# Label sums on TensorE, gated residuals in token order, and V of the second graph attention spread by SBUF-to-SBUF transfers

## The edit

The label sums become twelve products of a constant matrix with the labels (turned on the host, converted by ScalarE), accumulated in PSUM during the start; five VectorE operations, and copies by ScalarE, make the edge biases of all chunks from them. The output projection and the first MLP's down projection put tokens on the partitions; their biases enter as a product with ones, and the gates are multiplied in from a token-ordered table that 32 transfers fill. V of the second graph attention is spread by 64 transfers on SyncE's queue. Loads are reordered, and so are the stage orders of all four engines.

```diff
@@ loads, SyncE's queue
-            sp.dma_start(adjs[:, :, :], adj.rearrange("(t p) e -> p t e", p=P)).then_inc(ld_adj, 16)
+            sp.dma_start(w1s[:, 0:W1AT["wq"]], w1[:, 0:W1AT["wq"]]).then_inc(ld_wc, 16)
+            sp.dma_start(wblk[:, :, :].rearrange("p g k -> p (g k)"), wblk_d).then_inc(ld_wblk, 16)
+            for g, n in enumerate(GROUPS):
+                sp.dma_start(adjs[g][0:NL * n, :], adjT[g, 0:NL * n, :]).then_inc(ld_adj[g], 16)
...
             sp.dma_start(selT[:, :], selT_d).then_inc(ld_selT, 16)
...
+            sp.wait_ge(gates_done, 1)
+            for b in range(B):
+                sp.dma_start(gates[S * (b % BT):S * (b % BT) + S, b // BT, :],
+                             gaten[b:b + 1, :].unsqueeze(1).to_broadcast([1, S, 2 * D])).then_inc(ld_gates, 16)
+
+            for c in CH:
+                if c == 0:
+                    sp.wait_ge(zeroed, 1 + NC)
+                sp.wait_ge(v_in[c], 3)
+                for b4 in range(BT):
+                    for r in range(R):
+                        sp.dma_start(*value_block(2, c, b4, r)).then_inc(vb_dma[c], 16)
@@ spreading V
-            return eng.tensor_copy(vb[buf(a)][c][S * r:S * r + S, :, b4, :, DH * r:DH * r + DH],
-                                   src[:, :, :, DH * r:DH * r + DH])
+            return (vb[buf(a)][c][S * r:S * r + S, b4, :, :, DH * r:DH * r + DH],
+                    src[:, :, :, DH * r:DH * r + DH])
@@ values, TensorE
-                    pe.wait_ge(vb_pool[c], BT * R * (a + 1))
+                    if a < 2:
+                        pe.wait_ge(vb_pool[c], BT * R * (a + 1))
+                    else:
+                        pe.wait_ge(vb_dma[c], 16 * BT * R)
@@ start, ScalarE
+            for g, n in enumerate(GROUPS):
+                act.wait_ge(ld_adj[g], 16)
+                act.activation(adjf[g][0:NL * n, :], adjs[g][0:NL * n, :], ACT.Copy).then_inc(adj_float, 1)
@@ start, TensorE
-            keep_clock(a_lo[3], 4)
...
+            for g, n in enumerate(GROUPS):
+                pe.wait_ge(adj_float, g + 1)
+                for c in CH:
+                    even = S * (1 - c % 2)
+                    last = pe.matmul(edge_sum[c // 2], wblk[0:NL * n, g, even:even + P],
+                                     adjf[g][0:NL * n, CW * c:CW * c + CW],
+                                     start=(g == 0 and c % 2 == 0), stop=(g == len(GROUPS) - 1 and c % 2 == 1))
+            last.then_inc(edge_mm, 1)
...
-            keep_clock(b_lo[3], 6)
@@ edge_bias, VectorE (parts 0 to 4 for each chunk before)
-                        dve.tensor_tensor(wlab[:, :, :], lab,
-                                          wbb[:, 0:NL].unsqueeze(1).to_broadcast([P, T * S, NL]), ALU.mult))
-                    at[c]["edges"] = step(dve.tensor_reduce(e, lab, AX.X, ALU.add))
-                    at[c]["ebias"] = step(dve.tensor_reduce(eb, wlab[:, :, :], AX.X, ALU.add))
...
+                        dve.tensor_scalar(noedge[:, half, :], edge_sum[half][2 * S:P, :], 0.0, NEG,
+                                          ALU.is_le, ALU.mult))
...
+                    dve.transpose(edges[:, 0, :, :].rearrange("p b s -> p (b s)"),
+                                  edges[:, 1, :, :].rearrange("p b s -> p (b s)")).then_inc(edge_in, 1)
@@ edge, ScalarE
+                    for b2 in range(2):
+                        for j2 in range(2):
+                            at = S * (2 * j2 + b2)
+                            last = act.activation(edgeb[i][at:at + S, :, :, :], src[:, :, :, b2, :], ACT.Copy)
@@ gate and residual, VectorE
-                dve.scalar_tensor_tensor(out=xm[c][:, :].rearrange("p (b s) -> p b s", s=S),
-                                         in0=b_lo[c].rearrange("p (b s) -> p b s", s=S),
-                                         scalar=colof(name), in1=g, op0=ALU.add, op1=ALU.mult)\
-                    .then_inc(side[c], 1)
+                at[c]["gated"] = step(
+                    dve.tensor_tensor(xm[c][:, :].rearrange("p (t d) -> p t d", d=D),
+                                      b_lo[c].rearrange("p (t d) -> p t d", d=D),
+                                      gates[:, T * c:T * c + T, D * m:D * m + D], ALU.mult))
+
+            def add_gated(c):
+                dve.wait_ge(dve_step, at[c]["gated"])
+                dve.tensor_tensor(xres[c][:, :, :], xm[c][:, :].rearrange("p (t d) -> p t d", d=D),
+                                  xres[c][:, :, :], ALU.add).then_inc(x_ready[c], 1)
@@ bias and down projection, TensorE
+            def bias_rows(dst, k):
+
+                pe.matmul(dst.rearrange("p (t d) -> p t d", d=D), onesb[:, :],
+                          biasb[:, k, :].unsqueeze(1).to_broadcast([PARTS * B, T, D]), start=True, stop=False)
...
+                if i == 0:
+                    bias_rows(b_lo[c], m + 1)
+                for t in range(T):
+                    last = pe.matmul(b_lo[c][:, P * t:P * t + P], hid[c][:, i, P * t:P * t + P],
+                                     w("w2", i), start=False, stop=((i, t) == (MLP - 1, T - 1)))
-                elif name in ("res0", "res1"):
-                    pe.wait_ge(side[c], side_at["gate" + name[-1]])
-                    turn(a_lo[c], lambda t: xm[c][:, P * t:P * t + P], c).then_inc(turned[c], 1)
@@ GpSimd: left out
-                    pool.tensor_tensor(xres[c][:, :, :], xres[c][:, :, :],
-                                       rowb[:, 3, :].unsqueeze(1).to_broadcast([P, T, D]), ALU.add)\
-                        .then_inc(pool_add[c], 1)
```

More of the change, by code:

```diff
@@ L43 @@
 NL = 11
+KG = 11
+GROUPS = (KG, KG, S - 2 * KG)
 VW = R * DH + R
@@ L81 @@
             *_parts("stats3", 2), ("apply3", 0), *_parts("mod3", 2), ("res3", 0)],
-    "pool": [("rstd0", 0), *_parts("v0", 4), ("rstd1", 0), *_parts("v1", 4), *_parts("v2", 4), ("ysum", 0), ("ysum", 1), ("rstd2", 0), ("rstd3", 0), ("b2", 0)],
+    "pool": [("rstd0", 0), *_parts("v0", 4), ("rstd1", 0), *_parts("v1", 4), ("ysum", 0), ("ysum", 1), ("rstd2", 0), ("rstd3", 0)],
 }
[L86 to L89, removed]
+SHARED = {"act": [("last", 0), ("films", 0), *_parts("selT", PARTS), *_parts("zero", NC), *_parts("edge", NC)],
+          "dve": [*_parts("edge", 5), ("qself", 0)],
+          "pool": [*_parts("bias", PARTS), ("bout", 0), ("bvp", 0), *_parts("flags", NC)]}
 TURNS = {
[9 rows of a table removed]
+    "pe": "0123010001 1130033213 1222330200 2033010113 1321230120 0203020100 0211011010 0311000123 3300122110 "
+            "3202102222 3312331221 0321110232 0033202023 2331122033 0030023322 2111212313 0132230223 3210110133 "
+            "0133322221 2031112133 0330020102 2223000122 0111223111 3333113333",
+    "act": "ssssss000s 1113330222 0003313011 213212s230 0020s101s1 10s0003100 20233s22s3 1021110023 0122231122 "
+            "2033300303 2321212113 3322322111 0103333022 2113133000 2202211113 333",
+    "dve": "sss0010212 10s10033s3 12130s3301 2002321113 2013233020 2200001133 0001112121 3311030233 0222323201 "
+            "1210000202 3321300120 0002311122 2003210303 2320301122 0202110331 2213332321 2201320130 1212310303 "
+            "0130212321 0202023230 1212120103 1213123231 3313131131 33032313",
+    "pool": "s01ss30200 0133123131 202213s2s0 000ssss012 1212320331 2033122131 30213",
 }
@@ L135, with build @@
 MEMBERS = BT * (NT - 1)
-def build(nc, x, cond, condT, adj, cols, w1, w2, w3, consts, selT_d, rows, wb, out):
+def build(nc, x, cond, condT, adjT, wblk_d, cols, w1, w2, w3, consts, selT_d, rows, brows, out):
     ctx = ExitStack()
@@ L194, in build @@
         siluc = sb("siluc", [P, B])
-        mods = sb("mods", [P, 6, B])
+        mods = sb("mods", [P, 4, B])
+        gaterow = sb("gaterow", [B, 2 * D])
+        gaten = sb("gaten", [B, 2 * D])
+        gates = sb("gates", [P, NT, 2 * D])
+        brow = sb("brow", [1, 3 * D])
+        biasb = sb("biasb", [PARTS * B, 3, D], BF16)
+        onesb = sb("onesb", [PARTS * B, P], BF16)
         films = sb("films", [P, 4, B])
@@ L220, in build @@
         kx = [per_chunk("kx0_", [P, CB, R, S]), per_chunk("kx1_", [P, CB, R, NONGT])]
-        vb = [per_chunk(f"vb{a}_", [P, T, BT, J, VW]) for a in range(2)]
+        vb = [per_chunk(f"vb{a}_", [P, BT, T, J, VW]) for a in range(2)]
         pr = per_chunk("pr", [P, PAIRS, G, R, S])
         pr2 = per_chunk("pr2", [P, PAIRS, G, R, S])
+        adjf = [pr2[g][:, :, :, :, :].rearrange("p i g r k -> p (i g r k)") for g in range(len(GROUPS))]
+        adjs = [pr2[g][:, :, :, :, :].bitcast(I32).rearrange("p i g r k -> p (i g r k)") for g in range(len(GROUPS))]
+        brest = pr2[3][0:1, :, :, :, :].rearrange("k i g r s -> k i (g r s)")[:, :, 0:3 * D]
         mx = per_chunk("mx", [P, PAIRS, G * R])
@@ L262, in build @@
              "x_ready", "var_done", "xn_done", "xm_done", "v_in", "sub_done", "y_done", "side",
-             "rstd_done", "vb_pool", "pool_add", "stored"))
-        turned_at = _ordinals("mask", "x0", "gate0", "x1", "gate1", "self", "x2", "x3")
+             "vb_pool", "vb_dma", "pool_did"))
```

(134 more changed lines are left out.)

192 lines of the change are left out of this document (91 added, 101 removed), and 9 rows, old and new, of the table TURNS.

## What the kernel has to compute

```python
# _L1_cond_ref (B=32, S=32, H=128, 16 heads of 8)
x = x + g_msa[:, None, :] * (y @ Wo + bo)
xm2 = _modulate(_ln(x), sh_mlp, sc_mlp)
h = jax.nn.gelu(xm2 @ W1 + b1, approximate=False)
x = x + g_mlp[:, None, :] * (h @ W2 + b2)

# _L2_cond_ref; adj is 32 x 32 x 32 x 11 int32, exp_v is v
output = self_feat
for d in range(2):
    A = adj_f if d == 0 else jnp.swapaxes(adj_f, 1, 2)
    A = A[:, :, :NONGT, :]
    cond = A.sum(-1)
    vb = A @ w_bias + b_bias
    output = output + _gat_attention(self_feat, cond, vb, Wq[d], bq[d], Wk[d], bk[d], Wout[d], bout[d])
return exp_v + jax.nn.relu(output)

# _gat_attention, its softmax and products
aff = jnp.where(mask, aff, NEG) + label_bias[:, :, None, :]
w = jax.nn.softmax(aff, axis=-1)
out_t = jnp.einsum('bnhm,bmf->bnhf', w, kv)

# _L3_cond_ref, its last step
h = jax.nn.gelu(h @ mlp_w1 + mlp_b1, approximate=False) @ mlp_w2 + mlp_b2
return x_in + h
```

## Where the time went without the edit

| | before |
|---|---|
| median of 3 runs | 160.08 us (159.47 to 161.41) |
| the profiled execution, its own time | 159.94 us |
| its span in the profile | 158.2 us |
| TensorE products busy | 133.6 us (84%) |
| VectorE busy | 128.0 us (81%) |
| ScalarE busy | 99.8 us (63%) |
| GpSimd busy | 79.1 us (50%) |
| chain that ended last | VectorE 38%, TensorE 33%, GpSimd 19%, issue 7%; GpSimd's copies of V (L289) alone 17% |
| VectorE's work on the edge biases (7 groups, L572 to L593) | 3.5 + 3.5 + 3.5 + 3.9 + 1.2 + 1.0 + 0.7 = 17.3 us busy |
| 32 transposes of the normed tokens (L876) | 7.1 us busy |

### Profiler output for the unedited kernel

The page is one execution under the profiler, slowest core; times in us unless marked ns, Lnnn a source line. Parts: engine busy times, 40 slices in busy tenths (PEclk is TensorE's granted clock), DMA queues, the critical chain, the costliest instruction groups (busy, mean ns, idle before and its releaser), DMA issues.

```text
span 158.2 us, 5534 instructions
## 1 busy us (share of the span) xinstructions
PE 133.6 (84%) x2190; PEld 105.1 (66%) x2190; DVE 128.0 (81%) x439; ACT 99.8 (63%) x210; POOL 79.1 (50%) x260
## 2 busy tenths in 40 slices
PE   7999589888975999997999997794699448989992
PEld 4888448666544777775878785573487337669891
DVE  0478898999999999997556947998998999699711
ACT  3593699999688948756799897671254200374340
POOL 3075325878845202483658878888854131202800
PEclk9999956999999999999999999999659985899999
DMA  4999400000000000000000000000000000000004
GB/s 139 305 404 300 177 6 2 6 0 4 4 0 4 0 0 6 0 0 4 0 6 0 4 4 4 4 2 4 6 4 2 4 0 0 0 2 4 0 0 133
DMA packets 4634, 6.11 MB, mean 39 GB/s; under 512 B 704, under 2 KB 3936, under 8 KB 4480
## 3 DMA queue, kind: packets, MB, share of 16 engines
q1 hardware_dynamic: 3872, 5.47, 10.3%
q10 hardware_dynamic: 736, 0.30, 0.7%
HBM read 5.24 MB, written 0.52 MB: 36 GB/s over the span
## 4 chain that ended last, share of the span: by engine, by line
DVE 38%; PE 33%; POOL 19%; issue 7%; ACT 1%; POOLq 0%; DVEq 0%
POOL vb L289 17%; PE bank L883 6%; PE bank L1027 5%; PE bank L942 4%; PE bank L1014 3%; DVE pr L727 3%; DVE st L644 3%; DVE mx L723 3%; PE bank L987 2%; PE bank L952 2%; DVE edgeb L590 2%; DVE y L747 2%; PE bank L944 2%; PE bank L893 2%; DVE xm L682 2%
## 5 line engine op out<-in xcount | busy, mean ns | idle before, releaser
L289 POOL COPY vb<-vS 32x64 f32<-32x64 f32 x192 | 50.3, 262 | 17.5 <-DVE vS L691 6.3
L369 POOL TENSOR_TENSOR rstd<-var,half 128x2 f32<-128x2 f32 x16 | 11.6, 725 | 40.9 <-DVE var L652 20.4
L473 ACT ACTIVATE kx<-bank,kbias,cst 128x160 f32<-128x160 f32 (+1 forms) x48 | 21.0, 531 | 0.0
L987 PE MATMUL bank<-cst,pr 128*128 128x128 f32 x96 | 16.0, 304 | 3.6 <-ACT pr L483 3.3
L483 ACT ACTIVATE pr<-pr 128x320 f32<-128x320 f32 (+1 forms) x24 | 12.0, 520 | 9.3 <-DVE pr L727 9.2
L493 ACT ACTIVATE pr<-bank,col 128x256 f32<-128x256 f32 x32 | 13.2, 475 | 5.7 <-PE bank L1014 5.7
L987 PEld LDWEIGHTS bank<-cst,pr 128*128 128x128 f32 x96 | 11.7, 154 | 6.6 <-ACT pr L483 4.4
L487 ACT ACTIVATE kx<-bank 128x512 f32<-128x512 f32 x24 | 14.0, 598 | 3.0 <-PE bank L987 3.0
L463 ACT ACTIVATE qT<-bank,bqs 128x256 f32<-128x256 f32 x16 | 7.7, 479 | 12.8 <-PE bank L944 12.7
L974 PE MATMUL bank<-kx,qT 32*32 32x80 f32 (+1 forms) x768 | 12.9, 249 | 3.1 <-issue 1.3
L974 PEld LDWEIGHTS bank<-kx,qT 32*32 32x32 f32 x768 | 9.2, 104 | 6.1 <-issue 4.7
(11 more groups left out here) (168 smaller groups left out, 327.0 us busy)
## 6 DMA issues: line engine op xcount, KB each, us to landing
adjs<-in_adj SPq DMA_DIRECT2D x1, 1408.0 KB, 11.5
w3s<-in_w SPq DMA_DIRECT2D x1, 1024.0 KB, 7.5
w1s<-in_w SPq DMA_DIRECT2D x1, 768.0 KB, 8.7
w2s<-in_w SPq DMA_DIRECT2D x1, 512.0 KB, 9.1
out<-xres SPq DMA_DIRECT2D x4, 128.0 KB, 2.0
w1s<-in_w SPq DMA_DIRECT2D x1, 384.0 KB, 5.4
xin<-in_x SPq DMA_DIRECT2D x2, 128.0 KB, 2.8
xin<-in_x ACTq DMA_DIRECT2D x2, 128.0 KB, 3.1
```

What stands on the lines that cost most here:

```text
L289: return eng.tensor_copy(vb[buf(a)][c][S * r:S * r + S, :, b4, :, DH * r:DH * r + DH], src[:, :, :, DH * r:DH * r + DH])
L369: pool.tensor_tensor(rstd[c][:, :], var[c][:, :], half[:, :], ALU.pow).then_inc(rstd_done[c], 1)
L473: last = act.activation(kx[i][c][:, :, r, 0:kn], b_hi[c][:, 0:CB * kn].rearrange("p (b k) -> p b k", k=kn), ACT.Identity, bias=kbias[:, a, ...
L987: last = pe.transpose(bank[c][i][:, P * g:P * g + P], w[c][:, i, g, :, :].rearrange("p r k -> p (r k)"), ident)
```

## Expected

VectorE and TensorE were taken to bound 40 to 70 us, GpSimd, TensorE and VectorE 80 to 112, with TensorE the wall after relief. Sum: 160 - 6 - 5 + 1 = 150 us, range 143 to 161.

## On the chip

The edit cost 6.6% of the run time.

| | before | after |
|---|---|---|
| median | 159.78 us (4 runs, 158.81 to 161.41) | 170.03 us (4 runs, 169.23 to 170.61) |
| ratio to before | | 1.066, 95% interval 1.0584 to 1.0736 |
| span of the profiled execution | 158.2 us | 167.4 us |
| VectorE busy | 128.0 us | 115.4 us |
| GpSimd busy | 79.1 us | 63.2 us |

What follows compares the result with a forecast made beforehand.

Steps and rivals of the forecast that it cites:

- a start that holds twelve label products and a 1.4 MB load: At the kernel's start, ahead of the mask: label products and load were put at a loss of 1 us.
- an issue at 0.43 us: On the queue of V transfers: 64 issues at about 0.43 us take 28 us, from about 78 to 106 us.
- The way to the other side: V transfers at 0.9 us each: last V at 136 instead of 117 us, kernel about 168; chance of slower 0.13.
- GpSimd's relief: Between 80 and 112 us: GpSimd loses 64 of 192 V copies, 16.8 us, and 4 additions; 5 us taken from this stretch.
- VectorE's relief: From 40 to 70 us: VectorE loses about 14 us of edge-bias work; 6 us taken from this stretch.
- both reliefs: VectorE and GpSimd relieved in the two stretches, 40 to 70 and 80 to 112 us: 11 us won.
- the wall behind VectorE: Once VectorE and GpSimd are relieved, TensorE at about nine tenths becomes the wall.
- The down projection in products of 128 columns: First MLP on TensorE: 8.4 us in products of 256 columns would become about 7.6 us, as the second already takes.

## Afterwards

### Why the prediction was wrong

It forecast 150 us; the kernel takes 170. The largest single cause of the slowdown is the load of the labels near the head of the load queue, about half of the 10 us lost. The main cause for the missing gain is the spreading of V, which moved from GpSimd to a queue that was no faster. With the labels not loaded the kernel took 164.89 us, and with V of the second graph attention not spread on top of that 158.7 us; by ratios 1.066, 1.0297 and 0.9881. The two together are 7.8% of the time, some 12.5 us.

**The start.** The prediction gave back 1 us for a start that holds twelve label products and a 1.4 MB load. The first mask product moved by 7.4 us, from 15.48 to 22.86, and the load alone is worth 5 to 6 us of the time. This is the step that failed most, a term put at 1 us without a sum behind it. It does not decide the sign alone, as without the load the kernel is still 3.0% slower than before. The labels stand ahead of the mask three times over. ScalarE converts them in program order ahead of the copy of the channel scores, so that VectorE, done with its ranking at 14.1 us, waited 5.53 us for a copy of 0.25 us. TensorE makes the label products, 24 instructions and 7.5 us busy, ahead of the mask product: the mask was ready at 20.8 us, and the last label products, which began when the last labels had landed at 18.2 us and were converted, ended at 21.33. And on the queue, the loads behind the labels land late: selT, the other operand of the mask product, came at about 20 us instead of 6.4. So by these times it would not have been enough to move ScalarE's copy ahead of its conversions; no run tried it.

And the bytes came slowly: 232 GB/s from 8 to 18 us where the loads before ran at 405 from 6 to 12 us, with the DMA engines just as busy (1.04 and 1.01). Cutting the larger part of each label load to a number of rows divisible by 16 (112 and 9 in place of 121, 96 and 14 in place of 110) brought the landing forward by 2.2 us and the time down to 167.71 us, though the mask product came only 0.46 us earlier. The Trainium skill ("DMA: Bandwidth & Descriptors", section "Why a DMA increments its semaphore by 16 and not by 1") says that the number of DMA engines is the largest one up to 16 that divides the slowest dimension of both sides, by which I estimate 11 for 121 and for 110 rows. The trace agrees with it as far as the direction goes: 18.23 against 16.05 us. It is not the whole cause, since the loads cut so still ran at 246 GB/s from 6 to 16 us, and with no labels loaded the rate from 6 to 8 us was 225 GB/s, where the kernel before had 408. Why the loads are slow there stays open.

**V by transfers.** The prediction priced an issue at 0.43 us, a value read from one load of weights, and had the last V landed at 106 us. The start that it gave, 78 us, was met with 77.56. The way to the other side that it named had 0.9 us each and 136 us. Measured were 0.75 us each (back to back) and a landing at about 131 us, much nearer to that other way. Part of the delay is no price of an issue: V of the second chunk was ready only at 92.9 us, and the queue had waited 4.4 us for it. The queue takes 52.19 us for what GpSimd would copy in 64 x 0.262 = 16.8 us of its own time, by the mean of its copies before. With labels not loaded, the kernel with transfers took 164.89 us, the one with GpSimd's copies 165.4, and the one with no spreading 158.7. So the 5 us that were to come from GpSimd's relief did not come: the relief is real (15.9 us of busy time) but GpSimd then stood idle for 13.52 us, waiting in program order for VectorE's output of the first graph attention, while TensorE's last products of the second waited for the transfers (4.2 us in all with the labels not loaded).

**VectorE's relief.** That VectorE would lose about 14 us of the edge biases was nearly right (12.6 us over all its work). That this would be worth 6 us was not. With the labels not loaded and V not spread at all, the change is worth 1.2% (ratio 0.9881, interval 0.9795 to 0.9966), about 2 us of 160, where 11 were forecast from both reliefs. The step that failed here is the wall behind VectorE: the prediction looked at TensorE only, which was indeed full (9.69 and 8.97 of 10 us from 70 to 90 us), and put the work that ScalarE got at nothing. ScalarE got 16 copies of the edge biases, 16 x 0.41 = 6.6 us, and three conversions, and was busy 8.90 and 9.21 of the same 10 us, where VectorE was busy 4.36 and 4.49. With these copies moved to GpSimd the kernel without label loads went from 1.0297 to 1.0138 of before, 2.5 us. With the labels not loaded and these copies moved, the kernel is still 1.4%, about 2 us, slower than before. That rest was traced to no single step: the orders of all four engines changed as well, and the gates now come by 32 transfers of 26.38 us in all. What these cost or give alone was not measured.

**TensorE.** The down projection in products of 128 columns takes 8.7 us of busy time, where 7.6 were expected and 8.4 were paid before, a small miss.

The three prices (5.8 us for the load, 6.7 for the spreading of V, 2.5 for the edge copies, each from ratios times 160) were taken one on top of the other or on the same base; the last two were not tried together. The price of the spreading is against a spread that costs nothing. The kernel before pays for its spread too, and how much was not measured, so the prices don't add up to the 10 us between the two kernels.

### What to carry to other kernels

Work moved off a busy engine has to be followed to where it lands, in time as well as in amount: here the mask stood behind 1.4 MB of labels in the load queue, in ScalarE's order and in TensorE's, and leaving out that load alone gave back 5.1 of the 10 us lost. When a late operand seems to be the cause, see also when its user was free: the mask was ready 2 us before TensorE took it up. Before GpSimd copies become many small transfers, read the price of an issue from a transfer of the same kind, multiply it by their number, and set the last landing against the time of the last use. And when two ways of doing a piece of work come out equal, run a kernel that leaves the piece out: only that told whether it was on the path.

### What the runs showed of the hardware

- Issuing a transfer from SBUF to SBUF of 32 partitions with eight runs of 32 bytes each took 0.61 us in the median (0.59 to 1.87) on SyncE's queue, where ordinary loads ahead of the rest took 0.42 to 0.47; from issue to landing it was 1.9 us. Five of the 31 issues that lie on the chain that ended last took 1.1 to 1.9 us, for a reason that was not looked into. Four steps of the chain of the kernel after, start and duration in us:

```profile
95.48 0.61 SPq L341
96.14 0.62 SPq L341
96.80 1.55 SPq L341
98.39 0.60 SPq L341
```

- The DMA engines were little used meanwhile (share 0.17 from 84 to 124 us), which speaks for the issuing as what set the pace, not the data; no run took the two apart.
- The 32 transfers that spread one row of gates over 32 partitions each were no cheaper: 26.38 us for the 32, and the DMA share was 0.76 from 40 to 50 us for 43 GB/s.
- While label loads of 121 rows of 4 KB came in, from 8 to 18 us, the core moved 232 GB/s with the DMA engines' busy share at 1.04; the loads before moved 405 at 1.01. A busy share near one did not mean a high rate here.
- TensorE waited 3.63 us for the labels up to 13.66 us, and its granted clock went to 0.50 from 14 to 16 us; the eight label instructions of the last group ran after it was back at full clock. Around the late V, from 120 to 130 us, the granted clock was 0.52, where the kernel before had 0.66 from 110 to 120 and 0.70 from 130 to 140.
